# Row maxima four heads at a time, first normalisation on ScalarE, scatters ahead of GpSimd's additions: an attention and mixture-of-experts block

### Which function is being tuned?

```python
# x: 4 sequences of 256 tokens, 256 channels; 16 heads of 16; 8 experts, top 2, hidden 176
mod = (silu(c) @ wmod)                       # six vectors a sequence: sa, ca, ga, sb, cb, gb
ga, gb = sign(g) * max(|g|, 0.25)            # for both
h = layernorm(x) * (1 + ca) + sa
q, k, v = split(h @ w_atten.T); q, k = rope(q), rope(k)
att = softmax(causal(q @ k.T / sqrt(16)))    # 16 heads
x = x + ga * ((att @ v) @ w_proj.T)
h = layernorm(x) * (1 + cb) + sb
probs = softmax(h @ gate_w.T)                # best two of eight kept, not renormalised
y = sum over the two experts: prob * (silu(h @ w1.T) * (h @ w3.T)) @ w2.T
y = y + (silu(h @ sw1.T) * (h @ sw3.T)) @ sw2.T   # shared expert
x = x + gb * y
```

### What does the change do?

Four things change. The row maxima of the first token tile (whose queries see 128 keys) are taken for four heads in one bank of 512 columns instead of two heads in 256, so that a sequence has 12 groups instead of 16. For the sequences after the first, ScalarE does the normalisation (in two passes, the mean first, which GpSimd negates) and the modulation, which VectorE did. The exponentials of the fourth sequence's gate scores are done by ScalarE instead of as a power on GpSimd; those of the third stay a power, under a name of its own ahead of the later scatters. GpSimd's additions of the shared expert's output come at lag 5 instead of 3.

```diff
--- before.py
+++ after.py
@@ -73,13 +73,13 @@
 
 BACK_SECOND = {**BACK_AT, "rank": 40, "send0": 41, "send1": 42, "send2": 47, "send3": 47}
 BACK_THIRD = {**BACK_AT, "n_turn1": 26, "proj1": 28, "stats": 29, "norm": 30, "h2_turn": 34, "gate": 36, "g_turn": 37,
-              "route": 38, "tag": 40, "rank": 40, "send0": 40, "send1": 40, "send2": 41, "send3": 41}
+              "route": 38, "power": 38, "tag": 40, "rank": 40, "send0": 40, "send1": 40, "send2": 41, "send3": 41}
 BACK_LAST = {"y_out0": 10, "y_out1": 17, "spread": 17, "yy_turn": 18, "nn_turn": 19, "pproj": 20,
              "stats": 20, "norm": 21, "h2_turn": 22, "gate": 23, "gg_turn": 24, "plan": 26,
              "route": 24, "tag": 25, "rank": 25, "send0": 25, "send1": 25, "send2": 25, "send3": 25}
 BACK_NAMES = ("y_out0", "y_out1", "spread", "y_turn0", "n_turn0", "y_turn1", "proj0", "n_turn1", "proj1", "yy_turn",
               "nn_turn", "pproj", "stats", "norm", "h2_turn", "gate", "g_turn", "tag", "rank", "gg_turn", "route",
-              "send0", "send1", "send2", "send3", "plan")
+              "send0", "send1", "power", "send2", "send3", "plan")
 FIRST = FRONT_FIRST["stats"]
 
 
@@ -116,7 +116,7 @@
     return n - (NTILES - LATE) * SHARED if shared_half(n) is None else None
 
 
-LAST = JOBS + NJOBS + 3
+LAST = JOBS + NJOBS + 5
 
 
 SETTLE = FRONT_FIRST["stack1"] + 6
@@ -152,6 +152,19 @@
 
 
 STEPS_ALL = range(FIRST, LAST + 1)
+MAXIMA_GROUPS = 6
+
+
+def maxima_at(step):
+
+    b, k = divmod(step - MAXIMA, STEPS)
+    c, t, pp = k // 8, k // 4 % 2, k % 4
+    if not 0 <= b < B or (t == 0 and pp % 2):
+        return None
+    heads = 2 if t else 4
+    return (2 * b + c) * MAXIMA_GROUPS + (2 + pp if t else pp // 2), b, c, t, 2 * pp, heads
+
+
 
 
 def turns(*uses):
@@ -246,6 +259,7 @@
         ntop = sb("ntop", [P, TILES])
         ex = sb("ex", [P, TILES, EXPERTS])
         z = sb("z", [P, TILES])
+        negmean = sb("negmean", [P, TILES])
         euler = sb("euler", [P, 1])
         below = sb("below", [P, TILES, EXPERTS])
         rz = sb("rz", [P, TILES])
@@ -324,7 +338,7 @@
         S = {n: sem(n) for n in """ld_const ld_c ld_wmod ld_wmod_late ld_ident ld_x0 ld_x ld_qkv ld_proj ld_gate ld_part0 ld_part1
             pad_ready xs_clear consts_ready vones_ready ones_ready y_clear fixed_even fixed_odd chain_v chain_p
             c_exp c_silu mod_done mod_copied mod_ready modt_full modT_ready wqkv_hi wqkv_ready
-            wproj_hi wproj_ready gate_hi gate_ready part_hi part_ready ln1_var ln1_rstd ln1_xn h_hi
+            wproj_hi wproj_ready gate_hi gate_ready part_hi part_ready ln1_var ln1_rstd ln1_xn ln1_mean ln1_centred h_hi
             h_ready rope_added qk_hi stack0_even stack0_odd stack1_even stack1_odd sq_full sq_free m_hi
             m_even m_odd st_full p_exp pv_done y_out t_full t_free a_full a_free b_full b_free
             ln2_var ln2_rstd ln2_xn mods_stored ld_gb spread_ready y_hi x1_ready rows_ready h2_hi
@@ -516,6 +530,8 @@
 
             def inverse_root(ln, ready):
 
+                if ln == 0:
+                    G.tensor_scalar(negmean[:, :], mv[:, 0, :, 0], -1.0, None, ALU.mult).then_inc(S["ln1_mean"], 1)
                 link(G.tensor_scalar(veps[:, ln, :], mv[:, ln, :, 1], EPS, None, ALU.add))
                 G.tensor_tensor(rstd[:, ln, :], veps[:, ln, :], neghalf[:, :], ALU.pow).then_inc(ready, 1)
 
@@ -536,7 +552,7 @@
                     if (stage, name) == ("back", "stats"):
                         pool.wait_ge(S["ln2_var"], b + 1)
                         inverse_root(1, S["ln2_rstd"])
-                    if name == "route" and b >= 2:
+                    if name == "power":
                         pool.wait_ge(S["top_ready"], b + 1)
                         link(G.tensor_tensor(below[:, :, :], sco[:, :, :],
                                              ntop[:, :].unsqueeze(2).to_broadcast([P, TILES, EXPERTS]), ALU.add))
@@ -552,14 +568,15 @@
                             pool.wait_ge(S["xs_clear"], 16 * PADS)
                         scatter(TILES * b + t, r)
 
+                for n in jobs_at(step, 5):
+                    if shared_half(n) is not None and shared_half(n) % SHARED == SHARED - 1:
+                        i = shared_half(n) // SHARED
+                        pool.wait_ge(S["shared_out"], i + 1)
+                        G.tensor_tensor(x_sb[:, i, :], x_sb[:, i, :], shared_y[:, i % 2, :], ALU.add)\
+                         .then_inc(S["shared_added"], 1)
                 for n in jobs_at(step, 3):
                     j = expert_tile(n)
                     if j is None:
-                        i, half = divmod(shared_half(n), SHARED)
-                        if half == SHARED - 1:
-                            pool.wait_ge(S["shared_out"], i + 1)
-                            G.tensor_tensor(x_sb[:, i, :], x_sb[:, i, :], shared_y[:, i % 2, :], ALU.add)\
-                             .then_inc(S["shared_added"], 1)
                         continue
                     pool.wait_ge(S["y_copied"], j + 1)
                     pool.wait_ge(S["row_known"], j + 1)
@@ -616,10 +633,28 @@
                     key = stage, name, b
                     if key in T_TURN and name not in ("h_turn", "y_turn0", "y_turn1", "g_turn", "rank"):
                         act.wait_ge(S["t_full"], T_TURN[key] + 1)
+                    if (stage, name) == ("front", "norm") and b:
+                        act.wait_ge(S["t_full"], T_TURN["front", "h_turn", b - 1] + 1)
+                        act.wait_ge(S["ln1_mean"], b + 1)
+                        for t in range(TILES):
+                            last = nc.scalar.activation(xn[:, 0, t, :], x_sb[:, TILES * b + t, :], ACT.Identity,
+                                                        bias=negmean[:, t:t + 1])
+                        last.then_inc(S["ln1_centred"], 1)
+                        act.wait_ge(S["ln1_centred"], b)
+                        act.wait_ge(S["ln1_rstd"], b + 1)
+                        for t in range(TILES):
+                            last = nc.scalar.activation(xn[:, 0, t, :], xn[:, 0, t, :], ACT.Identity, scale=rstd[:, 0, t:t + 1])
+                        last.then_inc(S["ln1_xn"], 1)
                     if name == "h_turn":
                         if b:
                             act.wait_ge(S["b_full"], B_TURN["front", "qkv1", b - 1] + 1)
                             act.wait_ge(S["h_ready"], b)
+                            act.wait_ge(S["rope_added"], 4 * b)
+                            act.wait_ge(S["t_full"], T_TURN[key] + 1)
+                            for k in range(KC):
+                                last = nc.scalar.activation(hf[:, k * T:(k + 1) * T], TB[:, k * T:(k + 1) * T], ACT.Identity,
+                                                            bias=modT[:, k, b:b + 1], scale=modT[:, 2 + k, b:b + 1])
+                            last.then_inc(S["t_free"], 1)
                         act.wait_ge(S["t_free"], T_TURN[key] + 1)
                         nc.scalar.copy(h_p[0][:, :], hf).then_inc(S["h_hi"], 1)
                         if b == 1:
@@ -669,7 +704,7 @@
                     if name == "gate":
                         act.wait_ge(S["b_full"], B_TURN[key] + 1)
                         nc.scalar.copy(g8[:, :], BB[0:EXPERTS, 0:T]).then_inc(S["b_free"], 1)
-                    if name == "route" and b < 2:
+                    if name == "route" and b != B - 2:
                         act.wait_ge(S["top_ready"], b + 1)
                         for t in range(TILES):
                             last = nc.scalar.activation(ex[:, t, :], sco[:, t, :], ACT.Exp, bias=ntop[:, t:t + 1],
@@ -736,6 +771,8 @@
             VE.tensor_tensor(csilu[:, :, :], cT[:, :, :], csilu[:, :, :], ALU.mult).then_inc(S["c_silu"], 1)
 
             def stats(ln, b):
+                if ln == 0 and b:
+                    dve.wait_ge(S["ln1_xn"], b)
                 for t in range(TILES):
                     link(VE.bn_stats(st6[:, ln, t, :], x_sb[:, TILES * b + t, :]))
                 VE.bn_aggr(mv[:, ln, 0, :], st6[:, ln, 0, :])
@@ -835,7 +872,7 @@
 
                 mine = slice(TILES * b, TILES * (b + 1))
                 dve.wait_ge(S["exp_ready"], b + 1)
-                if b >= 2:
+                if b == B - 2:
                     link(VE.tensor_reduce(z[:, :], ex[:, :, :], AX.X, ALU.add))
                 link(VE.reciprocal(rz[:, :], z[:, :]))
                 link(VE.tensor_tensor(pr[:, :, :], ex[:, :, :], rz[:, :].unsqueeze(2).to_broadcast([P, TILES, EXPERTS]),
@@ -884,17 +921,14 @@
 
             dve.wait_ge(S["ld_x0"], 16)
             for step in STEPS_ALL:
-                n = step - MAXIMA
-                if 0 <= n < B * STEPS:
-
-                    b, k = divmod(n, STEPS)
-                    c, t, pp = k // 8, k // 4 % 2, k % 4
+                if maxima_at(step):
+                    n, b, c, t, first, heads = maxima_at(step)
                     dve.wait_ge(S["sq_full"], n + 1)
-                    if b and k % 8 == 0:
```

(55 more changed lines are left out.)

### What does the profiler show before the change?

How to read it: one execution, slowest core, us unless ns; L and a number is a source line. 1 busy time by engine, 2 the same in 40 slices (tenths; PEclk the granted TensorE clock), 3 DMA queues, 4 the chain that set the end, 5 groups by cost and what they waited for, 6 DMA issues and landing times.

```text
span 281.7 us, 5518 instructions
## 1 busy us (share of the span) xinstructions
PE 222.8 (79%) x1709; PEld 182.0 (65%) x1709; DVE 195.6 (69%) x565; ACT 119.6 (42%) x277; POOL 79.6 (28%) x95
## 2 busy tenths in 40 slices
PE   6788676959978997699779879887479999999600
PEld 2352444837856886587647669676369999999500
DVE  7564866675868788857775777878249777675366
ACT  4345622332654363435466662313134655655200
POOL 6121010011100111050100602567602544544572
PEclk9799998797999999969989979999979999999955
DMA  6999823773495005520703560002262334411093
GB/s 191 358 337 337 219 78 112 228 237 131 157 236 174 0 6 148 182 80 2 236 0 108 154 184 2 0 2 96 76 165 60 94 108 127 131 60 37 1 312 134
DMA packets 29973, 37.33 MB, mean 133 GB/s; under 512 B 4068, under 2 KB 24805, under 8 KB 29946
## 3 DMA queue, kind: packets, MB, share of 16 engines
q1 hardware_dynamic: 24234, 28.89, 34.9%
q0 software_dynamic: 1872, 4.23, 4.3%
q10 hardware_dynamic: 3840, 3.86, 4.2%
HBM read 16.60 MB, written 14.86 MB: 112 GB/s over the span
## 4 chain that ended last, share of the span: by engine, by line
PE 43%; DVE 22%; DMA 11%; issue 8%; SPq 6%; POOL 5%; ACT 5%; POOLq 0%; ACTq 0%; DVEq 0%
PE ST L1123 9%; PE A L1123 5%; PE Y L1123 4%; SPq L441 4%; DVE rowmax L897 3%; DMA wstage<-in_w 3%; PE Y L1176 3%; PE TB L1123 3%; PE SQ L1162 2%; DMA rows<-in_wqkv 2%; PE SQ L1325 2%; POOL xs L523 2%; PE ST L1143 2%; PE ST L1092 2%; DMA rows<-ys 2%
## 5 line engine op out<-in xcount | busy, mean ns | idle before, releaser
L897 DVE TENSOR_REDUCE rowmax<-SQ 128x2 f32<-128x256 f32 (+1 forms) x64 | 34.4, 551 | 13.4 <-PE SQ L1162 13.1
L613 ACT ACTIVATE PR<-ST 128x384 f32<-128x384 f32 x64 | 31.1, 491 | 24.8 <-PE ST L1143 24.4
L1162 PE MATMUL SQ<-arena_lo,arena_hi 126*128 126x256 f32 (+1 forms) x128 | 30.2, 323 | 0.0
L566 POOL DMA_INDIRECT ys<-V,target x23 | 22.4, 972 | 26.6 <-DVE target L1075 22.7
L1143 PE MATMUL ST<-arena_hi,arena_lo 128*128 128x256 f32 (+1 forms) x128 | 28.4, 304 | 0.0
L523 POOL DMA_INDIRECT xs<-rows,slot x16 | 17.4, 1088 | 36.1 <-DVE slot L864 32.0
L1158 PE MATMUL SQ<-mask_b,ident_b 128*128 128x256 bf16 x64 | 19.2, 299 | 7.5 <-DVE rowmax L897 4.3
L535 POOL TENSOR_TENSOR ra<-ra,rb 128x256 f32<-128x256 f32 x8 | 7.8, 969 | 60.6 <-DVE rb L942 60.6
L698 ACT ACTIVATE ra<-ST 128x176 f32<-128x176 f32 x39 | 12.4, 317 | 28.4 <-PE ST L1123 28.4
L1162 PEld LDWEIGHTS SQ<-arena_lo,arena_hi 126*128 126x128 f32 x128 | 21.7, 212 | 0.1
L1143 PEld LDWEIGHTS ST<-arena_hi,arena_lo 128*128 128x128 f32 x128 | 20.6, 202 | 1.0
(11 more groups left out here) (266 smaller groups left out, 658.2 us busy)
## 6 DMA issues: line engine op xcount, KB each, us to landing
wstage<-in_w SPq DMA_DIRECT2D x14, 352.0 KB
xs<-gb_bc SPq DMA_DIRECT2D x9, 520.0 KB, 9.3
xs<-gb_bc ACTq DMA_DIRECT2D x7, 520.0 KB, 4.0
PR<-xs SPq DMA_DIRECT2D x19, 130.0 KB, 2.1
arena_hi<-qk_hi SPq DMA_DIRECT2D x16, 128.0 KB, 3.0
arena_lo<-qk_hi SPq DMA_DIRECT2D x16, 128.0 KB, 3.0
spread<-mods SPq DMA_DIRECT2D x4, 384.0 KB, 4.0
wstage<-in_wmod SPq DMA_DIRECT2D x1, 1024.0 KB, 6.9
```

The source lines that it names most:

```text
L566: G.indirect_dma_start(out=ys[:, :], out_offset=bass.IndirectOffsetOnAxis(ap=target[:, j % XR:j % XR + 1], axis=0), in_=yrow[:, j % YR, :] ...
L613: nc.scalar.activation(PR[:, n % PSLOTS, :], ST[n % 2][:, 0:3 * P], ACT.Exp, scale=D ** -0.5)\
L897: VE.tensor_reduce(rowmax[:, t, col:col + 2], src, AX.X, ALU.max).then_inc(S["sq_free"], 1)
L1162: last = M(bk[:, e, 0:(t + 1) * P], unit(0, b, c)[0:Q_ROWS, at + t * P:at + (t + 1) * P], unit(1, b, c)[0:Q_ROWS, at:at + (t + 1) * P], st ...
```

### What were the times without the change?

| | |
|---|---|
| median of 3 | 283.84 us (282.74 to 284.94) |
| the profiled execution | 283.81 us, span 281.7 us |
| PE busy | 222.8 us, 79% |
| DVE busy | 195.6 us, 69% |
| ACT busy | 119.6 us, 42% |
| POOL busy | 79.6 us, 28% |
| granted TensorE clock, mean | 0.922 |

### Did it help?

The edit cost 1.6% of the run time.

The changed kernel takes 287.66 us (median of 4 runs, 286.42 to 287.82), the kernel before 283.29 us beside it (4 runs, 282.68 to 284.94). The ratio is 1.0164, 95% interval 1.0119 to 1.0209: slower by 1.6%, 4.4 us. The profiled execution took 287.62 us, span 285.7 us against 281.7 us.

The account below looks back on a forecast made before the run. The prediction took the end to be bound by a chain through GpSimd's scatters, the last weight load and the expert tiles. It summed 283.8 - 4.1 (scatters) + 0.5 (later additions) - 1.5 (attention) = 278.7 us, between 275.5 and 283.

Parts of the forecast that it names:

- between its exponentials: Attention: ScalarE gets the work moved from VectorE between its exponentials, most of it off the path; no cost counted.
- 1.5 us of gain: Attention: gain counted from VectorE's fewer reductions, modulation and subtractions, mostly off the path: 1.5 us.
- The scatters' gain of 4.1 us: Last eight scatters: without the fourth sequence's power on GpSimd, all land and the last weight load follows 4.1 us earlier.
- The later additions: Shared additions behind the scatters: VectorE waits once during the scatters, where it waited before too; 0.5 us taken back.
- 2.3 us less reducing: Attention: VectorE loses 32 reductions of 0.415 us for 16 of 0.687, 2.3 us, within the small gain.
- The prediction's way to the other side: ScalarE's in-order waits delay score exponentials 1.5 us per sequence, function switches delay jobs: 287 us; slower by over 1%: 0.09.

Follow-up runs that it names:

- GpSimd's part alone: The kernel before with only the fourth sequence's exponential on ScalarE, the power under its own name and the additions at lag 5: 282.71 us, ratio 1.0014.

### Why was the prediction wrong?

**The outcome.** 278.7 us was forecast, in a range of 275.5 to 283.0; 287.66 us was measured, slower by 1.6% (1.2 to 2.1%). The main cause is the first normalisation of the later sequences on ScalarE. With that alone given back to VectorE, and everything else of the change kept, the kernel took 283.87 us, 1.0027 times the kernel before (0.9986 to 1.0069), where the whole change has 1.0164.

**ScalarE's work was taken to fit between its exponentials.** This is the step that failed with the largest price. The prediction let ScalarE, busy 42% of the span, take the normalisation "between its exponentials" at no cost and counted 1.5 us of gain from relieving VectorE; the runs put the cost at 3.8 us (287.66 against 283.87). But a share of the span doesn't say what stands behind the new work in the engine's order. ScalarE takes one exponential of the scores for each head; counted from 0 over all four sequences, and late meaning later than in the kernel before, this is what happened. At head 4, where the third sequence is normalised, ScalarE waited 1.28 us for GpSimd's mean and then normalised for some 1.8 us, and behind that stood a weight cast, two exponentials and the cast of the maxima's high part, which VectorE and TensorE were waiting for: that exponential came 4.69 us late, the one ahead of it 1.40. In the kernel before with only normalisation and modulation moved, the same jump was 3.3 us and the time 286.08 us against 283.18 (1.0116 times, 1.0041 to 1.0191). The Trainium skill says of the engines (PSUM — Partial Sum Buffer, section Engine vs sequencer instructions): the queues of ScalarE, VectorE and GpSimd are strictly first in, first out. The trace agrees: the cast of the weights, which ran at 55.53 us before, started at 60.22, right behind the last normalising pass.

**It isn't only the wait.** Moving the normalisation one step later in ScalarE's order took away the 1.28 us wait and let cast and first exponential go ahead; the kernel still took 287.88 us and the next head was still 4.81 us late, since the maxima's cast was still behind the work. The transposes of the normalised rows use the PSUM bank that the maxima hold, so a late maxima cast delays them too: in the changed kernel the rows were ready at 60.3 us and their transposes began at 62.88.

**The first sequence pays as well.** Before any exponential of the scores, the second sequence's normalisation stands ahead of the cast that ends the first sequence's front. ScalarE after, and then before:

```profile
23.29 0.90 ACT L640 ACTIVATE xn<-x_sb,negmean 128x256 f32<-128x256 f32 x2
24.23 0.91 ACT L646 ACTIVATE xn<-xn,rstd 128x256 f32<-128x256 f32 x2
25.04 0.56 ACT L679 CAST qk_hi<-TB 128x512 fp32r<-128x512 f32 x1
```

```profile
23.42 0.58 ACT L644 CAST qk_hi<-TB 128x512 fp32r<-128x512 f32 x1 [0.27 <-PE TB L1206]
```

The cast comes 1.62 us later, and the first exponential 1.19 us. In the kernel before with only normalisation and modulation moved, the cast came 1.52 us later and the first exponential 0.51.

**A lower clock goes with it.** The waiting shows in TensorE's granted clock too. Stretches of 2 us after; the columns are length, busy time of PE, PEld, DVE, ACT and POOL with their instructions, then the clock, the DMA share and GB/s:

```profile
64.00:66.00 2.00, 1.41 (x7) 1.11 (x5) 0.00 (x0) 1.55 (x4) 0.00 (x0) 0.50 0.06 14
66.00:68.00 2.00, 0.94 (x2) 0.83 (x3) 1.29 (x2) 0.47 (x2) 0.00 (x0) 0.50 0.75 266
...
70.00:72.00 2.00, 2.00 (x12) 1.84 (x11) 1.77 (x4) 0.37 (x1) 0.57 (x1) 0.50 0.00 0
```

From 62 to 72 us TensorE stood at 0.50 (1.2 GHz), after a stretch (60 to 62) in which it was busy 0.57 of 2 us. Before, the 0.50 lasted for one such stretch, 64 to 66, and parts of its neighbours. With only normalisation and modulation moved, the third sequence's first QKV product was late by nearly the same, 3.15 us against 3.37, but the granted clock was back at 1.00 from 66 us on; the first twelve products took 1.64 + 0.71 us, where they took 2.90 + 1.28 in the changed kernel, and at head 8 the lateness was down to 1.61 us, not 4.03. So with the same hold-up the clock made 1.8 us of difference in these twelve products alone. How much of the 4.4 us is this and how much the waiting itself the runs don't separate; against the kernel before, whose clock was low here too, the third sequence's first six products (PE A) took 2.90 us after and 2.89 before, and only the next six differ, 1.28 against 1.01.

**The scatters' gain of 4.1 us was mis-sized.** The prediction took the power of 2.90 us off GpSimd and moved all eight scatters forward with the first. With this part alone the kernel took 282.71 us against 283.03 (0.9980 to 1.0048 times): no gain that can be told from nothing. Counted from the third sequence's slots, the last scatter came 0.8 us sooner (13.08 us instead of 13.84, both with this part alone and in the whole change): that is the size of the term. There are two errors in the 4.1 us. The third of the eight scatters belongs to the fourth sequence, so only two can use the early start; after those GpSimd waited 3.25 us, and the last scatter started at 198.64 us against 198.72 before. And the fourth sequence's slots come hardly earlier, though the exponential itself is done at 190.62 us, 0.9 us after the start of the negated best score (ntop) that it reads. ScalarE in the changed kernel:

```profile
186.60 1.28 ACT L710 ACT_TABLE_LOAD   x1
189.95 0.30 ACT L710 ACTIVATE ex<-sco,ntop 128x8 f32<-128x8 f32 x1 [2.07 <-DVE ntop L857]
...
190.65 1.28 ACT L733 ACT_TABLE_LOAD   x1
```

The first table load is hidden behind the wait for the scores, but the second holds back the Silu of the running job. VectorE, in its own order, multiplies that Silu's result at 192.29 us before it turns to the routing, so it starts on the probabilities only at 193.22. From the start of the negated best score (ntop) to the start of the slots it took 194.69 - 189.75 = 4.94 us, before 190.74 - 185.57 = 5.17 us. The Trainium skill (ScalarE: Activation LUTs, section What ACT_TABLE_LOAD costs) has 1283 ns for such a load, and the trace agrees. It has 2.66 us for a whole switch, with a drain; here the Silu started at 191.94 us, 1.32 us after the last exponential had ended, and the measurement decides.

**The later additions ended level with the load.** 0.5 us was allowed for them. With GpSimd's part alone VectorE waited 5.27 us, up to 200.47 us, for the first late addition, 2.28 us before; then TensorE's first products of a job took 1.62 and 1.76 us at a granted clock of 0.50, which in the expert stage, at the full clock, take 0.71 and 0.97. The cast of the last weights no longer waited for their load (2.75 us before) but came behind this chain, at 208.05 us against 208.12. That is no loss, since the load, issued at 203.74 us, would have landed at 208.03 (an estimate with the 4.29 us of before). With all of the change but the normalisation, the cast waited 0.26 us for the load again; in the changed kernel it started at 211.69 us, with the load issued at 207.22 and so landed at about 211.5: some 0.2 us for the additions. Both ways hang on the last scatter.

**The maxima gave nothing.** 2.3 us less reducing was counted as part of a small gain. Alone they took 284.41 us, 1.0047 times (1.0002 to 1.0093); VectorE's wait for TensorE ahead of the reductions rose from 13.1 to 13.8 us. TensorE's waits for a reduction fell from 4.3 us to 1.6 and brought nothing either, so VectorE's reductions weren't what set the pace.

**What held.** The prediction's way to the other side was this one: ScalarE held up in order by GpSimd's mean and root, 287 us. It was given a chance of 0.09. Its price was 1.5 us a sequence; the jump at the third was 3.3 us, at the fourth 1.4, of which 0.9 to 1.0 also came in kernels in which VectorE normalised. That its 287 us lies near the 287.66 is in part luck: it let the hold-up and the switch of functions eat up a gain of 4.1 us that was 0.8. ScalarE's timeline at these places would have told more: it shows in the kernel before that the weight cast, two exponentials and the maxima's cast follow the exponential of head 3 almost without a gap.

**What stays open.** Whether the other parts add to the loss: 1.0116 with the normalisation and modulation moved alone and 1.0164 with everything have intervals that overlap. Why the lateness went from 6.28 us at head 24 to 8.21 at head 37 and back. Why the lateness of 5.72 us at the last exponential is 3.57 us at the cast of the last weights: of it 0.76 us come back between the third sequence's slots (4.18 us late) and the last scatter (3.42). The rest comes back before the slots, in a stretch where the clock was 1.00 after (164.9 to 189.2 us) and 0.93 before. Whether the modulation on ScalarE costs anything isn't resolved: with both given back the ratio was 0.9934 (0.9864 to 1.0005), with the normalisation alone given back 1.0027 (0.9986 to 1.0069).

### What carries over to other kernels?

Work moved to an engine that is idle half the time is still put in one place of its order: list what stands behind that place, who waits for it, and when the moved work's own inputs come, before counting the relief of the other engine. When a wait is taken off a chain of several transfers, check whose the second and third are; the gain is that of the last one, not of the first. And a function swapped to ScalarE beside another function costs the load back too, paid by whoever reads the next result.

### What did the runs show of the hardware that was not expected?

The attention stage differs from execution to execution by 1 to 2 us in code that is the same. With GpSimd's part alone, whose attention is that of the kernel before, heads 22 to 34 came 2.1 us late and the last 0.86 us, and the times of the kernel before itself went from 280.6 to 285.6 us over 23 runs. Differences of this size between two single traces carry no cause, and that holds for the jump of 1.36 us at head 20: with GpSimd's part alone the same head grew later by 0.96 us, with a granted clock of 0.50 just there (85.1 to 88.6 us). The jump of 3.3 us at head 4 does carry one: it was there in both kernels with the normalisation on ScalarE at that place, it came a head later, with 2.2 us, when the normalisation stood a step later, and it was at most 0.2 us in the four kernels without it.
